# Feed-forward stage of an audio tower: another order of the rows' preparation on four engines

### What is the reference?

```python
def _act_quant(x):
    scale = 127.0 / jnp.clip(jnp.max(jnp.abs(x), axis=-1, keepdims=True), 1e-05)
    return jnp.clip(jnp.round(x * scale), -128.0, 127.0) / scale
def _bitlinear(x, w):                      # weights are ternary
    return jnp.einsum('bsi,oi->bso', _act_quant(x), _weight_quant(w))
x = _layernorm(h)                          # h: 32 x 375 x 256
gate = silu(_bitlinear(x, w_gate))         # 256 -> 1024
up = _bitlinear(x, w_up)                   # 256 -> 1024
h = h + _bitlinear(gate * up, w_down)      # 1024 -> 256
```

### What does the change do?

On ScalarE the three squares of a batch's centred rows stood together at the end of the second tile; now one stands in the second tile and two in the third, behind the tile's SiLU and ahead of the scaling. TensorE turns the rows' first half in the second tile and the second half in the third, each behind gate and up; before, both stood in the third tile, around gate and up. ScalarE's copies of the halves move to the ends of the same tiles. VectorE computes the rows' factor ahead of the first tile's products (before, behind them) and the rows' largest values ahead of the third tile's products (before, at the end of the second tile). GpSimd centres and adds the residual ahead of the tile's quantisation; before, behind it. The amount of work is the same; the squares' semaphore counts by one for each square.

```diff
--- before.py
+++ after.py
@@ -1164,16 +1164,15 @@
                     fb, ft = finishing(t, it)
                     if live(fb, 0):
                         turn_product(fb, ft)
-                    if t == TILES - 1 and live(it, TURN):
-                        turn_x(0, it + TURN)
                     if live(it, GATE):
                         gate_up(it, t, 0, parity)
-                    if live(it, GATE):
                         gate_up(it, t, 1, parity)
-                    if t == TILES - 1 and live(it, TURN):
-                        turn_x(1, it + TURN)
+                    if t == 1 and live(it, TURN):
+                        turn_x(0, it + TURN)
                     if live(fb, 0):
                         down(fb, ft)
+                    if t == 2 and live(it, TURN):
+                        turn_x(1, it + TURN)
 
             pe.wait_ge(weights_loaded, 32)
             run(pe, iteration)
@@ -1208,31 +1207,28 @@
                 nc.scalar.activation(x_ints_t[parity][:, half, :], x_ps[:, 0:T], ACT.Copy, bias=-MAGIC)\
                     .then_inc(x_copied, 1)
 
-            def norm(t, b):
-                if t == 1:
-                    act.wait_ge(centred_ready, b + 1)
-                    for i in range(TILES):
-                        last = nc.scalar.activation(junk[:, i, :], x_centred[:, i, :], ACT.Square,
-                                                    accum_out=x_squares[:, i:i + 1])
-                    last.then_inc(squares_ready, 1)
+            def square(tiles, b):
+                for i in tiles:
+                    nc.scalar.activation(junk[:, i, :], x_centred[:, i, :], ACT.Square, accum_out=x_squares[:, i:i + 1])\
+                        .then_inc(squares_ready, 1)
 
             def iteration(it, parity):
                 for t in range(TILES):
                     fb, ft = finishing(t, it)
                     if live(fb, 0):
                         copy_turned(fb, ft)
-                    if t == TILES - 1 and live(it, TURN):
-                        copy_x(0, it + TURN, 1 - parity)
                     if live(it, GATE):
                         gate(it, t, 0, parity)
-                    if live(it, GATE):
                         gate(it, t, 1, parity)
-                    if t == TILES - 1 and live(it, TURN):
-                        copy_x(1, it + TURN, 1 - parity)
+                    if t == 1 and live(it, NORM):
+                        act.wait_ge(centred_ready, it + NORM + 1)
+                        square((0,), it + NORM)
+                    if t == 2 and live(it, NORM):
+                        square((1, 2), it + NORM)
                     if live(fb, 0):
                         scale_down(fb, ft, parity if t == TILES - 1 else 1 - parity)
-                    if live(it, NORM):
-                        norm(t, it + NORM)
+                    if t > 0 and live(it, TURN):
+                        copy_x(t - 1, it + TURN, 1 - parity)
 
             run(act, iteration)
 
@@ -1264,13 +1260,12 @@
                 nc.vector.tensor_scalar(product_small[:, 1, col], product_small[:, 0, col], 127.0, MAX_FACTOR,
                                         ALU.mult, ALU.min).then_inc(product_step, 1)
 
-            def norm(t, b):
-                if t == 1:
-                    dve.wait_ge(centred_ready, b + 1)
-                    nc.vector.tensor_reduce(x_amax[:, :], x_centred[:, :, :], axis=AX.X, op=ALU.max,
-                                            apply_absolute_value=True).then_inc(amax_ready, 1)
-                    dve.wait_ge(amax_ready, b * 2 + 1)
-                    nc.vector.reciprocal(x_small[:, 4, :], x_amax[:, :]).then_inc(amax_ready, 1)
+            def largest_row(b):
+                dve.wait_ge(centred_ready, b + 1)
+                nc.vector.tensor_reduce(x_amax[:, :], x_centred[:, :, :], axis=AX.X, op=ALU.max,
+                                        apply_absolute_value=True).then_inc(amax_ready, 1)
+                dve.wait_ge(amax_ready, b * 2 + 1)
+                nc.vector.reciprocal(x_small[:, 4, :], x_amax[:, :]).then_inc(amax_ready, 1)
 
             def scale_x(b, parity):
 
@@ -1293,16 +1288,14 @@
 
             def iteration(it, parity):
                 for t in range(TILES):
-                    fb, ft = finishing(t, it)
+                    if t == 0 and live(it, TURN):
+                        scale_x(it + TURN, 1 - parity)
+                    if t == 2 and live(it, NORM):
+                        largest_row(it + NORM)
                     if live(it, GATE):
                         multiply(it, t, 0, parity)
                         multiply(it, t, 1, parity)
-                    if t == 0 and live(it, TURN):
-                        scale_x(it + TURN, 1 - parity)
-                    if live(it, GATE):
                         largest(it, t)
-                    if live(it, NORM):
-                        norm(t, it + NORM)
 
             run(dve, iteration)
 
@@ -1318,7 +1311,7 @@
                     .then_inc(product_quantised, 1)
 
             def gain_of_x(b):
-                wait_alone(pool, squares_ready, b + 1, passed)
+                wait_alone(pool, squares_ready, b * TILES + TILES, passed)
                 ts(x_small[:, 0, :], x_squares[:, :], 1.0 / E, LN_EPS, ALU.mult, ALU.add).then_inc(x_step, 1)
                 pool.wait_ge(x_step, b * X_STEPS + 1)
                 if later(b):
@@ -1339,7 +1332,7 @@
                 if not later(b):
                     wait_alone(pool, negmean_ready, 1, passed)
                 if later(b):
-                    wait_alone(pool, squares_ready, b, passed)
+                    wait_alone(pool, squares_ready, b * TILES, passed)
                     wait_alone(pool, amax_ready, b * 2, passed)
                     wait_alone(pool, x_quantised, b, passed)
                 tt(x_centred[:, :, :], resid[:, bass.ds(b * TILES, TILES), :],
@@ -1354,14 +1347,14 @@
                 for t in range(TILES):
                     if t == 0 and live(it, TURN):
                         quantise_x(it + TURN)
+                    if t == 0 and live(it, NORM):
+                        centre(it + NORM)
+                    if t == 1 and live(it, FINISH):
+                        add_residual(it + FINISH, 1 - parity)
                     if t == 2 and live(it, NORM):
                         gain_of_x(it + NORM)
                     if live(it, GATE):
                         quantise_product(it, t)
-                    if t == 0 and live(it, NORM):
-                        centre(it + NORM)
-                    if t == 1 and live(it, FINISH):
-                        add_residual(it + FINISH, 1 - parity)
 
             run(pool, iteration)
 
```

### Where does the old version spend its time?

One profiled execution on the slowest core, in us unless ns is written; L12 is line 12 of the kernel. 1 busy time (PEld: TensorE's weight loads), 2 busy tenths in 40 slices (PEclk: granted clock), 3 DMA queues, 4 the chain that ended last, 5 costly groups with the idle time before them and its releaser, 6 DMA issues. The chain is left out here.

```text
span 1850.8 us, 38440 instructions
## 1 busy us (share of the span) xinstructions
PE 1609.7 (87%) x10466; PEld 945.8 (51%) x10466; DVE 1471.8 (80%) x3622; ACT 1358.0 (73%) x2701; POOL 1086.1 (59%) x1742
## 2 busy tenths in 40 slices
PE   0489999999999999999999999999983989898987
PEld 0244455555455554454555445554432666666665
DVE  4378888888888888888888888888733778777875
ACT  3237877878877787877787887787673777777775
POOL 1335656666656656665666665665424676777774
PEclk9999999999999999999999999999895999999999
DMA  3223332333332333333333333233200001011011
GB/s 143 79 81 94 98 101 81 97 95 93 95 102 81 93 99 89 97 96 88 91 99 83 96 103 91 81 97 92 77 2 34 26 25 33 27 31 29 29 32 35
DMA packets 115014, 139.57 MB, mean 75 GB/s; under 512 B 8581, under 2 KB 101349, under 8 KB 114466
## 3 DMA queue, kind: packets, MB, share of 16 engines
q1 hardware_dynamic: 114978, 139.15, 26.8%
HBM read 68.81 MB, written 70.31 MB: 75 GB/s over the span
## 5 line engine op out<-in xcount | busy, mean ns | idle before, releaser
L717 DVE TENSOR_REDUCE maxima<-maxima_ps 125x1 f32<-125x375 f32 x1536 | 793.3, 541 | 113.8 <-PE maxima_ps L526 105.6
L592 ACT ACTIVATE probs<-scores_ps 125x750 f32<-125x750 f32 x768 | 590.0, 791 | 65.6 <-PE scores_ps L543 61.6
L526 PE MATMUL maxima_ps<-k_stack,q_stack 96*125 96x375 bf16 x1536 | 543.1, 360 | 78.3 <-DVE maxima L717 62.9
L526 PEld LDWEIGHTS maxima_ps<-k_stack,q_stack 96*125 96x125 bf16 x1536 | 209.3, 137 | 451.5 <-DVE maxima L717 340.0
L543 PE MATMUL scores_ps<-q_stack,k_stack 99*125 99x375 bf16 x1536 | 378.7, 328 | 2.1 <-ACT probs L592 1.8
L559 PE MATMUL heads_ps<-probs,values 125*32 125x375 f32 x3072 | 325.9, 496 | 0.0
L543 PEld LDWEIGHTS scores_ps<-q_stack,k_stack 99*125 99x125 bf16 x1536 | 211.1, 139 | 33.6 <-ACT probs L592 7.2
L1247 DVE SCALAR_TENSOR_TENSOR f_product<-gate_up_ps,f_gate_up_scale,f_silu 125x512 f32<-125x512 f32 x192 | 138.4, 748 | 83.3 <-ACT f_silu L1189 82.5
L1126 PE MATMUL gate_up_ps<-f_gu,f_x_ints_t 128*125 128x512 bf16 x768 | 184.7, 383 | 0.6 <-ACT f_x_ints_t L1208 0.6
L1317 POOL TENSOR_SCALAR f_product_ints<-f_product,f_product_small 125x1024 f32<-125x1024 f32 x96 | 107.6, 1121 | 81.9 <-DVE f_product_small L1264 81.9
L949 POOL TENSOR_TENSOR attn<-attn,w_vec 125x256 f32<-125x256 f32 x96 | 69.8, 728 | 112.5 <-ACT square_junk L638 112.4
(11 more groups left out here) (132 smaller groups left out, 2687.3 us busy)
## 6 DMA issues: line engine op xcount, KB each, us to landing
q_stack<-q_scratch SPq DMA_DIRECT2D x64, 562.5 KB, 4.7
q_scratch<-parts SPq DMA_DIRECT2D x64, 281.2 KB, 3.2
k_stack<-k_scratch SPq DMA_DIRECT2D x64, 281.2 KB, 5.2
q_scratch<-parts SPq DMA_DIRECT2D x64, 187.5 KB, 3.8
out<-f_result SPq DMA_DIRECT2D x32, 375.0 KB
k_scratch<-parts SPq DMA_DIRECT2D x32, 281.2 KB, 3.3
x_sb<-x SPq DMA_DIRECT2D x32, 187.5 KB, 4.7
k_scratch<-parts SPq DMA_DIRECT2D x32, 187.5 KB, 3.8
```

Of the source, the lines that this page charges most:

```text
L526: nc.tensor.matmul(maxima_ps[0:P, u % 2, 0:T], q_stack[parity][0:ROWS, head, tile_cols(t)], k_stack[parity][0:ROWS, head // 2, :], start=T ...
L592: nc.scalar.activation(probs[:, n % TILES, 2 * k:2 * k + 2, :], scores_ps[0:P, k, :, 0:T], ACT.Exp, scale=float(D) ** -0.5).then_inc(probs ...
L717: nc.vector.tensor_reduce(maxima[:, t, head:head + 1], maxima_ps[0:P, u % 2, 0:T], axis=AX.X, op=ALU.max)\
```

### What were the times without the change?

| what | value |
|---|---|
| median of 3 runs | 1851.7 us (1842.22 to 1851.89) |
| the profiled execution's own time | 1852.62 us |
| its span | 1850.8 us |
| window 1440 to 1820 us, steady feed-forward: PE, DVE, ACT, POOL busy | 340.38, 301.07, 295.30, 269.48 us of 380 |
| granted TensorE clock in that window | 1.00 |
| SiLU of one 125x512 half, L1189, mean | 0.686 us, 192 times |
| largest value of a product, L1255, mean | 1.217 us, 96 times |
| addition of the residual, L1350, mean | 1.817 us in that window |

### What was expected?

The prediction took orders, not any engine's total, to bound the 13.08 us batch, with a new GpSimd ring of 11.8, taken as 12.2 us; about 0.85 us less over some 30 batches is 25 us, giving 1828 us (1813 to 1844).

### What happened to the run time?

Run time went down by 1.2%.

| what | before | after |
|---|---|---|
| median | 1851.53 us (1842.22 to 1851.89, 4 runs) | 1827.14 us (1825.44 to 1829.76, 4 runs) |
| the profiled execution's own time | 1852.62 us | 1827.55 us |
| its span | 1850.8 us | 1825.6 us |
| steady window, PE, DVE, ACT, POOL busy | of 380 us: 340.38, 301.07, 295.30, 269.48 | of 360 us: 331.67, 332.07, 291.67, 267.30 |
| mean distance of two centrings, 6th to 29th batch | 13.02 us | 12.43 us |

The ratio of the times is 0.9881, with a 95% interval of 0.9848 to 0.9915: the change is faster by 1.2%.

The account below looks back on a forecast made before the run.

Parts of the forecast that it names:

- The step that failed: Feed-forward, ScalarE: 1.56 us lost per batch before copying the turned product; moving squares and row copies behind the SiLU removes it.
- the price: GpSimd: in exchange for ScalarE's moves, its other work stands ahead of its quantisation, expected to be the new ring.
- The prediction's ring: Feed-forward loop from ScalarE's third-tile copy through SiLU, squares, gain, GpSimd's quantisations and centring, to turning: 11.8 us a batch.
- queue steps: Allowance between the parts of the predicted ring, taking it from 11.8 to 12.2 us a batch.
- a little back for collisions: Unsized reserve in the kernel time forecast, kept beside the 25 us gain.
- 11.5 us a batch: ScalarE alone, with its new work in second and third tile, needs about this much.
- 0.85 us less in each batch: Feed-forward stage: predicted saving per batch, times some 30 steady batches, is 25 us.
- the stage's first and last batches: Fill and drain of the feed-forward stage: predicted to change little.
- The way to the other side: Residual addition and late gain each cost a few tenths more per tile: ring 13.4 us, kernel 1862 us; slower: chance 0.07.

### Why was the prediction right, and where its reasons were not?

- **The main cause.** The gain comes from two parts together: GpSimd doing centring and the residual ahead of a tile's quantisation, and VectorE giving the rows' factor ahead of the first tile's products. With these (and the rows' largest values at their new place, which no run put back alone) and ScalarE's and TensorE's lists as before, the kernel took 1830.8 us, 0.9889 of before, and a batch 12.47 us in place of 13.02; the whole change took 0.9881 and 12.43 us a batch.
- **Neither part gained anything without the other, as far as was run.** With GpSimd's order put back in the changed kernel it took 1860.8 us (1.0048), with the factor put back 1861.6 us (1.0059), and with GpSimd's order alone in the kernel before 1868.5 us (1.0097). Without the early factor GpSimd stands 1.7 to 1.9 us for it in each batch of the changed kernel, and centring then pushes the first tile's quantisation back. Without GpSimd's order centring comes late and each batch's first square waits 2.3 us. With both, centring ends 0.7 us before the first tile's quantisation begins, GpSimd's wait for the factor (29.4 us in 30 batches before) is gone, and so are ScalarE's 1.1 us a batch for centring. The early factor without GpSimd's order was run with ScalarE's and TensorE's new lists only; alone in the kernel before it was not.
- **The step that failed: what takes the 1.56 us away.** The prediction saw rightly that ScalarE copied the turned product 1.56 us late in each batch before, behind a wait for centring and three squares. It gave the credit to the squares and row copies moving behind the SiLU, and treated GpSimd's new order as the price. It is the other way round: with the squares left ahead of that copy, but centring early, the copy began 0.04 us after the product was turned. Beside the other two parts, the new places on ScalarE and TensorE are worth nothing that can be measured.
- **The ring** (the loop of waits that sets the length of a batch). The prediction's ring went over GpSimd: gain, third tile's quantisation, rows' quantisation, centring, first tile's quantisation; 11.8 us by its sum, 12.2 with queue steps. That path is there, but GpSimd stands idle 0.71 us at its end, so it is about 12.44 - 0.71 = 11.7 us long. The chain of the kernel after goes from the gain over VectorE instead: factor, products, largest value; 12.43 us. Part of that length is a 3-element VectorE product that takes 1.01 us in place of 0.154, because GpSimd quantises at that moment; the scales behind it take 0.37 in place of 0.165 us. The prediction kept "a little back for collisions", but named none and gave it no size. Writing these small steps with one source, as eight instructions, made the batch 0.14 us shorter and the kernel no faster beyond the interval; what the collision costs in all stays open. ScalarE, which the prediction put at 11.5 us a batch, was busy 10.1 (291.67 us in 360).
- **The size.** Forecast were 0.85 us less in each batch, 25 us in 30. Measured were 13.02 - 12.43 = 0.59 us, 17.6 in 30 by the unrounded means. The forecast of 1828 us still met 1827.1 us. In the profiles, 4.1 us of the difference lie ahead of the changed stage, beside a lower granted clock there in the profile of before (0.83 against 1.00 in one stretch), and the remaining 3.5 us in the stage's first and last batches, which the prediction took as unchanged; there the granted clock differed, too (0.78 before and 1.00 after, from 1420 to 1440 us). So the time was met partly by terms that were not in the sum, and that part was luck.
- **The way to the other side** (residual and gain holding the quantisation, 1862 us) did not come with the whole change, but the time did with half of it: leaving out either GpSimd's order or the early factor gave 1861 to 1862 us, by GpSimd's and ScalarE's waits above.

### What carries over to other kernels?

An engine that runs its list in order is a link in several rings at once, so moving work ahead on it pays only if what that work needs is moved ahead as well; price such parts together, and undo them one at a time to see which of them carry the gain. Where one engine stands for a second one, look first for why the second comes late, before taking the work behind the wait out of the way. Count a forecast's terms against the profiles even when the total was met.

### What did the runs show of the hardware?

- A 3-element VectorE product of two SBUF tensors took 0.154 us with GpSimd idle and 1.01 us where it was issued just after GpSimd had begun a 125x1024 quantisation; it ended with that quantisation (1628.48 + 1.12 = 1629.60). The Trainium skill, in "SBUF — State Buffer", section "Who interferes with whom", says that a VectorE instruction with two SBUF inputs contends with a GpSimd instruction that reads SBUF, and that the later one is blocked in full; the trace agrees, with 0.86 us here. VectorE's products of gate and up, which read one operand from PSUM, kept 0.75 us.
- Which instruction is blocked can change from batch to batch: with the factor 0.02 us behind the start of GpSimd's quantisation it took 0.17 us, with 0.15 us it took 0.98. It was so in all steady batches (1440 to 1780 us) of the changed kernel, of the one with ScalarE's and TensorE's lists put back, of the one with GpSimd's order put back, and of the one whose product of gain and largest value was written with one source: small two-source instructions that began 0.01 to 0.06 us behind a quantisation's start took 0.15 to 0.17 us, and those that began 0.08 to 0.35 us behind it stood until it ended. So the later instruction was not blocked where it began within 0.06 us.
- Small instructions with one source were not all free of it: those of one column took 0.20 to 0.21 us beside the quantisation, but the scales, of three columns, took 0.38 to 0.46 us in part of the batches when these steps were written with one source, against 0.22 to 0.25 in the rest, and then ended 0.02 us behind GpSimd's instruction.
- With GpSimd's new order alone in the kernel before, the granted clock fell in every fourth batch, after TensorE had stood 1.89 us for a quantisation, to a mean of 0.89 over the batch, and eight gate and up matmuls took 2.79 instead of 1.73 us there. Such a batch took 14.82 us, the others 13.14 to 13.31, though every second batch had a wait of 1.89 us. Waits of TensorE can so cost more than their own length.
